# Layer 1: retention queries from the raw rows, the deviation applied to the result, and another order of VectorE's work

**Trace summary.** The page is one execution under the profiler, slowest core; times in us unless marked ns, Lnnn a source line. Parts: engine busy times, 40 slices in busy tenths (PEclk is TensorE's granted clock), DMA queues, the critical chain, the costliest instruction groups (busy, mean ns, idle before and its releaser), DMA issues. The chain is left out here.

```text
span 688.9 us, 9420 instructions; the slowest of 8 cores (685.3 to 688.9 us)
## 1 busy us (share of the span) xinstructions
PE 526.6 (76%) x3488; PEld 287.5 (42%) x3488; DVE 481.0 (70%) x964; ACT 241.6 (35%) x386; POOL 237.8 (35%) x230
## 2 busy tenths in 40 slices
PE   3597989898879989999876257886487896373895
PEld 3343445452634536464524222342232433242463
DVE  1512857679696876969698858887759587645582
ACT  0112343525234342625333048885210651020121
POOL 0200231707127180716174157784110232211341
PEclk9877899999989989999969559998589998678799
DMA  7531020202002010101000068100000000000000
GB/s 202 144 112 32 0 74 1 93 1 98 37 1 92 1 61 2 61 2 61 2 0 1 0 117 263 38 1 0 1 0 1 1 2 1 0 0 1 0 0 31
DMA packets 15459, 26.52 MB, mean 38 GB/s; under 512 B 3845, under 2 KB 9390, under 8 KB 15286
## 3 DMA queue, kind: packets, MB, share of 16 engines
q1 hardware_dynamic: 15414, 25.92, 12.7%
HBM read 24.85 MB, written 1.33 MB: 38 GB/s over the span
## 5 line engine op out<-in xcount | busy, mean ns | idle before, releaser
L443 POOL TENSOR_SCALAR_AFFINE_SELECT pt<-pt 128x1024 f32<-128x1024 f32 x64 | 71.0, 1131 | 164.4 <-ACT pt L527 164.2
L527 ACT ACTIVATE pt<-psum 128x1024 f32<-128x1024 f32 x64 | 62.1, 1023 | 56.4 <-PE psum L684 56.4
L894 DVE TENSOR_REDUCE top<-psum 128x8 f32<-128x264 f32 (+1 forms) x64 | 50.3, 827 | 45.1 <-PE psum L657 44.9
L620 PE MATMUL psum<-wckv,xt 128*128 128x512 f32 x128 | 69.0, 678 | 0.8 <-ACT xt L499 0.8
L620 PEld LDWEIGHTS psum<-wckv,xt 128*128 128x128 f32 x128 | 38.1, 314 | 21.4 <-issue 12.4
L706 PE MATMUL psum<-pt,v 128*32 128x512 f32 x256 | 37.1, 652 | 12.7 <-POOL pt L443 9.7
L1358 POOL TENSOR_TENSOR h<-up,gate 128x512 f32<-128x512 f32 x32 | 40.7, 1290 | 11.9 <-ACT up L1514 11.4
L682 PE MATMUL psum<-qt,kpad 32*128 32x512 f32 x256 | 39.0, 681 | 2.3 <-ACT pt L527 2.3
L652 PE MATMUL psum<-kpad,qt 32*128 32x258 f32 (+3 forms) x512 | 30.3, 351 | 8.9 <-DVE top L894 2.9
L1508 ACT ACTIVATE gate<-psum,sw 128x512 f32<-128x512 f32 (+1 forms) x48 | 33.0, 696 | 10.2 <-PE psum L1476 5.1
L924 DVE STREAM_TRANSPOSE nt<-psum 128x512 f32<-128x512 f32 x32 | 22.6, 706 | 17.1 <-PE psum L706 16.9
(11 more groups left out here) (340 smaller groups left out, 1101.6 us busy)
## 6 DMA issues: line engine op xcount, KB each, us to landing
xin<-in_x SPq DMA_DIRECT2D x8, 512.0 KB, 6.0
ctx_t<-in_ctx_t SPq DMA_DIRECT2D x8, 512.0 KB, 4.6
xres<-in_x_mirrored SPq DMA_DIRECT2D x8, 512.0 KB, 3.7
rot<-in_rot SPq DMA_DIRECT2D x1, 1024.0 KB, 11.1
raw_weight<-in_l0f_down SPq DMA_DIRECT2D x1, 704.0 KB, 6.3
f_raw<-in_l1f_down SPq DMA_DIRECT2D x1, 704.0 KB, 9.8
raw_weight<-in_l0f_gate SPq DMA_DIRECT2D x1, 640.0 KB, 5.4
raw_weight<-in_l0f_up SPq DMA_DIRECT2D x1, 640.0 KB, 4.8
```

The lines of the kernel that those rows point to most:

```text
L443: pool.affine_select(out=p, in_=p, pattern=[[0, 2], [1, S]], compare_op=ALU.is_ge, fill=0.0, base=1, channel_multiplier=-CF).then_inc(mask ...
L527: act.activation(pt[:, n % 2, 2 * i:2 * i + 2, :], quad[:, 2 * i:2 * i + 2, :], ACT.Exp, scale=D ** -0.5)\
L620: last = pe.matmul(KV[:, :], xt[:, k, i:i + CF * (NC - 1) + 1:CF], wckv[:, i, k, :], start=i == 0 and k == 0, stop=i == CF - 1 and k == KT ...
L894: last = dve.tensor_reduce(top[:, t, :, 2 * f:2 * f + 2], quad[:, :, OFF[t]:OFF[t] + 2 * nk].rearrange("p r (e k) -> p r e k", e=2), AX.X, ...
```

**Old kernel.**

- median of 3 runs: 691.33 us (690.88 to 691.43)
- profiled execution, its own time: 690.66 us
- its span, slowest core: 688.9 us
- busy in the span: PE / DVE / ACT / POOL: 526.6 / 481.0 / 241.6 / 237.8 us
- granted TensorE clock, mean over the span, core 3: 0.881
- own-batch block: about 494 to 628 us of the span

**Computes.**

```python
x = x + attn(layernorm(x))          # differential attention, causal
x = x + retention(layernorm(x), ctx)
x = x + fp4_ffn(layernorm(x))

def attn(x):
    q, k, v = x @ Wq.T, x @ Wk.T, x @ Wv.T         # 16 half heads of 16, 8 value heads of 32
    a = softmax(q k * scaling + causal)
    o = (a[0] - lam * a[1]) @ v                    # two softmaxes for each head
    o = o * rsqrt(mean(o * o) + EPS) * (1 - LAMBDA_INIT)
    return o @ Wo.T

def retention(query, ctx):
    q, k, v = query @ Wq, ctx @ Wk, ctx @ Wv
    q, k = xpos(q), xpos(k, inverse)               # rotate pairs of columns
    return ((q @ k.T) * decay_mask) @ v

def fp4_ffn(x): ...                                # weights w_gate, w_up, w_down in blocks of 16, each quantised
```

**Modification.** Normalising a row is subtracting its mean and dividing by its deviation. The change takes the retention queries from the rows before the attention's result is added: `x_raw @ C Wq + o @ (Wo.T C Wq)`, where `C` (`centre`) subtracts the mean. Both products of weights are made on the chip in turns 2 and 3 of the quantised layer, from two more loaded tensors. The division by the deviation is done at the end, on the retention's result, by a scale for each row. The second normalised copy of the rows, its turning and its projection from it are gone; the raw rows are turned at the start of the block instead. VectorE's steps of weight quantising are spread in another order, and the second half's squares are made by VectorE.

```diff
-OWN_LOADS = 16 * (len(OWN_WEIGHTS) + 8)
+OWN_LOADS = 16 * (len(OWN_WEIGHTS) + 10)
...
+                g["centre"], g["d_wo_n"], g["r_wqo"] = g["wg"][:, :, 0:D], g["wu"][:, :, 0:D], g["wd"][:, 0:KT, :]
...
-            ctx_t, early = g["r_ctx_t"], B - 2 * KT
+            ctx_t, early = g["r_ctx_t"], B - 2 * KT - 2
...
-                        if j < KT:
-                            done = pe.matmul(pb[1][:, :], g["r_wk"][:, k, P * j:P * (j + 1)], ctx_t[:, k, :], start=k == 0, stop=k == KT - 1)
+                        if 2 <= j < 4:
+                            f = j - 2
+                            done = pe.matmul(pb[1][:, :], g["r_wk"][:, k, P * f:P * (f + 1)], ctx_t[:, k, :], start=k == 0, stop=k == KT - 1)
                             continue
                         for t in range(2):
-                            c = P * (2 * (j - KT) + t)
-                            done = pe.matmul(pb[1][:, D * t:D * (t + 1)], ctx_t[:, k, c:c + P], g["r_wv"][:, k, :],
+                            if j < 2:
+                                lhs, rhs, c = (g["centre"], g["d_wo_n"])[j], g["r_wq"], P * t
+                            else:
+                                lhs, rhs, c = ctx_t, g["r_wv"], P * (2 * (j - 4) + t)
+                            done = pe.matmul(pb[1][:, D * t:D * (t + 1)], lhs[:, k, c:c + P], rhs[:, k, :],
...
+                    if j < 2:
+                        dst, scale = (g["r_wq"], g["r_wqo"])[j][:, :, :], (1.0, 1.0 - LAMBDA_INIT)[j]
+                        copied = act.activation(dst, pb[1][:, :].rearrange("p (t n) -> p t n", t=KT), ACT.Copy, scale=scale)
+                    else:
+                        copied = act.activation(g["r_parts"][:, j - 2, :], pb[1][:, :], ACT.Copy)
+                    copied.then_inc(ctx_copied.sem, 1)
...
+    sp.dma_start(g["centre"], ins["centre"]).then_inc(g["own_in"], 16)
+    sp.dma_start(g["d_wo_n"], ins["d_wo_n"]).then_inc(g["own_in"], 16)
...
-        x_banks = (0, 3)
+        x_banks, raw_banks, y_bank, rq_bank = 0, 6, 6, 3
...
+            copy_columns(raw_banks, xr_t, raw_turned, raw_copied)
+            copy_columns(x_banks, xt, turned, xt_done)
...
-            copy_weight(0)
-            square(1)
-            copy_weight(1)
-            copy_columns(1, rxt)
-            copy_weight(2)
+            for n in range(3):
+                copy_weight(n)
...
+            def add_queries(k, w, src):
+
+                for f in range(KT):
+                    last = pe.matmul(pb[rq_bank + f][:, :], w[:, k, P * f:P * (f + 1)], src[:, k, :], start=w is g["r_wq"] and k == 0,
+                                     stop=w is g["r_wqo"] and k == KT - 1, skip_group_check=True)
+                return last
+
+            def project_out(k):
+
+                for t in range(TT):
+                    last = pe.matmul(pb[y_bank + t // 2][:, D * (t % 2):D * (t % 2 + 1)], ot[:, k, P * t:P * (t + 1)], g["d_wo"][:, k, :],
+                                     start=k == 0 and t % 2 == 0, stop=k == KT - 1, skip_group_check=True)
+                    if k == KT - 1 and t % 2:
+                        last.then_inc(y_done, 1)
+
+            columns(raw_banks, x, raw_turned)
+            pe.wait_ge(xh_done, 1)
+            columns(x_banks, xh, turned)
...
+                add_queries(k, g["r_wq"], xr_t)
+            pe.wait_ge(ot_done, 1)
+            add_queries(0, g["r_wqo"], ot)
             turn_weight(1)
-
-            for k in range(KT):
-                pe.wait_ge(ot_done, k + 1)
-                for t in range(TT):
-                    last = pe.matmul(pb[3 + t // 2][:, D * (t % 2):D * (t % 2 + 1)], ot[:, k, P * t:P * (t + 1)], g["d_wo"][:, k, :],
-                                     start=k == 0 and t % 2 == 0, stop=k == KT - 1, skip_group_check=True)
-                    if k == KT - 1 and t % 2:
-                        last.then_inc(y_done, 1)
-
-            pe.wait_ge(d_added, 2)
-            columns(1)
-            pe.wait_ge(xt_done, 2 * KT)
-            for f in range(KT):
-                project(pb[3 + f][:, :], g["r_wq"], f, rxt).then_inc(rq_done, 1)
-            turn_weight(2)
+            pe.wait_ge(num_turned, NU)
+            pe.wait_ge(den_turned, NU)
+            project_out(0)
+            pe.wait_ge(ot_done, KT)
+            add_queries(1, g["r_wqo"], ot).then_inc(rq_done, 1)
+            project_out(1)
+            pe.wait_ge(w_copied, 2)
             pe.wait_ge(rot_done, 4)
             for kt in range(TT):
                 bank, c = score_at[kt]
...
                     done = pe.matmul(pb[bank][:, c:c + nq], rk[:, f, P * kt:P * (kt + 1)], rq[:, f, P * kt:S],
                                      start=f == 0, stop=f == KT - 1)
                 done.then_inc(rs_done, 1)
+            turn_weight(2)
...
-            norm(0)
+            def weight(n, *steps):
+
+                for i in steps:
+                    if n and i == 0:
+                        dve.wait_ge(w_step, 9 * n)
+                    nb = raw[n].shape[1] // BLOCK
+                    if i < 7:
+                        fp4_front(dve, (blocks(raw[n], n), ws[:, 0, 0:nb], ws[:, 1, 0:nb], ws[:, 2, 0:nb], blocks(wa, n), blocks(wm, n),
+                                        w_step, 9 * n), steps=(i,))
+                    elif i == 7:
+                        dve.wait_ge(w_step, 9 * n + 7)
+                        fp4_back(dve, blocks(wa, n), blocks(wm, n), ws[:, 1, 0:nb], blocks(raw[n], n), w_step, 9 * n + 7)
+
+            moments(0)
+            normalise()
             products(0, rk_raw[:, 0, :], rk_raw[:, 1, :])
-            weight_front(0, range(1))
+            weight(0, 0)
...
-            weight_front(0, range(1, 7))
+            weight(0, 1, 2, 3, 4, 5, 6, 7)
             turn_den(0)
+            weight(1, 0, 1, 2)
             turn_num(0)
-            weight_back(0)
-            weight_front(1, range(3))
+            weight(1, 3, 4, 5)
             turn_den(1)
+            weight(1, 6)
             turn_num(1)
-            weight_front(1, range(3, 6))
+            weight(1, 7)
+            turn_den(2)
             square_sums(0)
-            turn_den(2)
+            weight(2, 0, 1, 2)
+            turn_num(2)
             rms_norm(0)
-            turn_num(2)
-            weight_front(1, range(6, 7))
-            weight_back(1)
+            weight(2, 3, 4)
             turn_den(3)
             turn_num(3)
+            dve.wait_ge(o_done, KT)
+            dve.tensor_tensor(sq[:, 1, :, :], o[:, 1, :, :], o[:, 1, :, :], ALU.mult).then_inc(sq_done, 1)
             square_sums(1)
+            weight(2, 5, 6)
             rms_norm(1)
-            weight_front(2)
+            dve.wait_ge(rq_done, 1)
+            products(1, pb[rq_bank][:, :], pb[rq_bank + 1][:, :])
             for n in range(2):
                 dve.wait_ge(y_done, n + 1)
                 xr = x[:, 2 * n:2 * n + 2, :]
-                dve.tensor_tensor(xr, xr, pb[3 + n][:, :].rearrange("p (t n) -> p t n", t=2), ALU.add).then_inc(d_added, 1)
+                dve.tensor_tensor(xr, xr, pb[y_bank + n][:, :].rearrange("p (t n) -> p t n", t=2), ALU.add).then_inc(d_added, 1)
+            weight(2, 7)
             dve.wait_ge(d_added, 2)
-            norm(1)
-            weight_back(2)
-            dve.wait_ge(rq_done, KT)
-            products(1, pb[3][:, :], pb[4][:, :])
+            moments(1)
...
+                dve.wait_ge(rstd_done, 2)
                 for t in (2 * n, 2 * n + 1):
                     bank, c = sum_at[t]
                     xr = x[:, t, :]
-                    dve.tensor_tensor(xr, xr, pb[bank][:, c:c + D], ALU.add).then_inc(r_added, 1)
+                    dve.scalar_tensor_tensor(xr, pb[bank][:, c:c + D], rstd[:, t:t + 1], xr, ALU.mult, ALU.add).then_inc(r_added, 1)
...
+        "d_wo": rows(a["L1_attn_Wo"].T), "d_wo_n": rows(a["L1_attn_Wo"]),
+        "centre": rows(np.eye(D, dtype=f) - f(1.0 / D)),
```

More of the change, by code:

```diff
@@ L1497, in copy_ctx @@
                     act.wait_ge(ctx_done.sem, j + 1)
-                    act.activation(g["r_parts"][:, j, :], pb[1][:, :], ACT.Copy).then_inc(ctx_copied.sem, 1)
+                    if j < 2:
[4 more added lines that the diff above has]
+                    copied.then_inc(ctx_copied.sem, 1)
                 def turn(b, first=False, last=False):
@@ L1732, in own_batch @@
         o = sb("d_o", [P, KT, S // 32, 32])
-        sq = sb("d_sq", [P, KT, S // 32, 32])
+        sq = xh[:, :, :].rearrange("p t n -> p (t n)").rearrange("p (f a c) -> p f a c", f=KT, c=32)
+        xr_t = sb("r_x_t", [P, KT, S])
         ms = sb("d_ms", [P, KT, S // 32])
@@ L1743, in own_batch @@
         rv = g["r_parts"][:, KT:2 * KT, :].rearrange("p j n -> p (j n)").rearrange("p (t n) -> p t n", t=TT)
-        rxt = xt
         raw = g["f_raw"]
@@ L1753, in own_batch @@
             (sem(n) for n in ("own_bn", "own_aggr", "own_eps_done", "own_rstd_done", "own_xh_done", "own_turned", "own_xt_done"))
+        raw_turned, raw_copied = sem("r_turned"), sem("r_copied")
```

(53 more changed lines are left out.)

**After the run.** The kernel now needs 1.8% less time.

The changed kernel takes 678.93 us (median of 3 runs, 677.74 to 679.08) against 691.33 us: a ratio of 0.982, 95% interval 0.9803 to 0.9836, so 12.4 us faster. Its profiled execution took 679.08 us, the span of its slowest core (core 5) is 677.4 us.

What follows compares the result with a forecast made beforehand. The prediction took the own block's end to be bound by engines waiting for one another: 691.3 us before, less 23.4 gained there, plus 5 of TensorE waiting for loads, gives 673 us, range 667 to 679.

Steps and rivals of the forecast that it cites:

- the sum: Whole kernel: 691.3 us before, less 23.4 gained in the own block, plus 5 lost in the quantised layer, gives 673.
- the relay behind the attention: End of the own block: VectorE, GpSimd, ScalarE and TensorE mostly wait for one another; queries rotated near 592 instead of 616.8 us.
- the products of weights in turn 2 wait for every own load: Quantised layer, turn 2: TensorE stands some 5 us plus 1.9 of projection, against about 2.5 of slack; taken as 5 us.
- the second output tile is turned about 4 us sooner: Own block: weight zero's last passes (3.5 us) fit VectorE's idle 4.12 us; tile turned at about 586 instead of 589.84.
- from the turned tile through two matmuls of 512 columns, 1.5 us, to the products: Own block, after the second tile: matmuls 1.5 us, products 2.5, rotation 1.3, so queries are rotated near 592.
- scores, adds, weight three's last passes and moments run side by side, and then the decay products: Own block: scores 4.6 us beside VectorE's adds 1.3, passes 3.25, moments 1.8; decay products end near 599 instead of 622.6.
- Forecast gain of the block: Own block: about 23.4 us gained, with the rest after the decay products (5.4 us) as before.
- The stall: Quantised layer, turn 2: TensorE's wait for loads, taken as 5 us; 7 us in the strongest opposite case, 698 us in total.

**Why the prediction came out as it did: direction right, range barely, the gain in the block too large.**

The forecast was 673 us with a range of 667 to 679; measured were 678.93 us and 12.4 us of gain instead of 18.3. That is just inside the range, and one of the three runs, with 679.08 us, lies outside it: the range held by little, and three terms of the sum were wrong.

**The main cause of the outcome.** The gain is the relay behind the attention made short: with the raw rows turned at the start of the block and the division by the deviation moved to the result, the way from the second output tile to the query products fell from 22.3 to 3.3 us (medians of the cores). The own block as a whole fell from 135.2 to 117.7 us. With the raw queries and the deferred division alone, in VectorE's old order, it was 11.5 us shorter than before (way to the products 7.6 us), with only VectorE's order changed 4.5 us (17.3 us), and together 17.5 us. Against it stand 6.3 us in the quantised layer, a wait for loads.

**The step that the products of weights in turn 2 wait for every own load, at a cost of about 5 us: right in its mechanism, 1.3 us too small.** TensorE stood 6.16 us for the last load, and the quantised layer took 92.3 instead of 85.9 us. With the three needed tensors loaded first on a semaphore of their own it took 85.8 us, so the wait is the whole cost; the two more products, and the 0.5 MB more as traffic, cost nothing without it. The forecast had the product at 1.9 us, but behind the standstill it took 3.52 (3.5 to 3.8 on the eight cores), which is more than the 1.3 us missed.

**The step that the second output tile is turned about 4 us sooner (586 instead of 589.84), because weight zero's last passes fit into VectorE's idle 4.12 us: failed.** Its turning ended 96.6 us after the block's start, before it was 96.4. VectorE's gap was idle, but GpSimd was not idle in it: it was masking. Beside VectorE's elementwise passes of the fp4 quantising GpSimd's instructions take longer: four masks took 5.45 instead of 2.45 us, and the second root with its addition took 4.98 instead of 3.10. With the two passes moved behind the root the pair took 3.10 us again, the tile came 1.9 us sooner, and the kernel took 676.65 us. One-input passes do it too: the 0.20 us addition took 0.70 beside a tensor_scalar pass of 0.88 us. VectorE's reduction does not: beside one of 1.61 us (576.58 to 578.19) the first addition took 0.20 us and the first root, begun at 577.70, its 2.92. The Trainium skill has the rule, in "SBUF — State Buffer", section "Who interferes with whom": a VectorE instruction with two SBUF inputs, or in a 2-port performance mode (open to tensor_scalar, not to a reduction on this chip), contends with a GpSimd instruction that reads SBUF, and the loser waits for the whole instruction. The trace agrees for the second root: VectorE's two-input pass of 1.63 us, begun 0.1 us ahead of it, ends at 591.82, and the root, issued at 590.29 and 2.90 us long alone, ends at 594.57, which is 0.15 us short of the end of the pass plus 2.90. It does not for the first: a VectorE multiplication with both inputs in SBUF (579.76 to 580.45) ran inside that root in 0.69 us, its usual time, and held up neither. Some 1.3 us more went to a lower clock of TensorE while the attention's row maxima were taken: from 535 to 541 us core 5 was granted 0.72, where the kernel before had 1.00 in that stretch. The attention sum ended 88.4 us after the block's start, and 87.1 on the seven cores that had no such dip in the kernel that loads the three needed tensors first. What set this dip off was not tried.

**The step from the turned tile through two matmuls of 512 columns, 1.5 us, to the products: mis-sized.** It took 3.3 us. Each of the two float32 matmuls is two instructions in the trace, so there are four. They took 3.24 us on core 5, at a granted clock of 0.59, behind a pause of 4.41 us of TensorE. The same four for the first tile took 1.88 us at 586.23, behind matmuls and no pause, so 0.4 us was missed in the size and the rest in the clock. With the two passes moved behind the root the pause was 2.54 us, and the four took 1.99.

**The step that scores, adds, weight three's last passes and moments run side by side, and then the decay products: right.** From the start of the products to the end of the decay products the forecast has 10.8 us (588.2 to about 599), measured were 10.8 by the median. That hides two groups: 10.2 us on the four cores where the scores took 4.55 us, and 11.4 on the four where they took 6.25, so a slower clock there showed for 1.2 of its 1.7 us.

**The sum.** Forecast gain of the block 23.4 us; less 0.8 at the attention's end (with only VectorE's order changed it came 3.1 us sooner and not 3.8, which the masks may explain, but no run isolated them), 1.3 for the clock under the row maxima, 1.9 for the root, 1.8 for the query matmuls and 0.1 behind the decay products, gives 17.5, as measured. The stall took 6.3 instead of 5. Both misses together are 7.2 us, and the forecast was off by 5.9: by luck, as the runs lie some 1.2 us further apart than the three stretches add up to.

**What stays open.** Why the last block, whose program is the same in all kernels, is granted a lower clock in some of them (62.6 instead of 59.4 us with only VectorE's order changed, 66.7 and 65.1 on two cores with the needed tensors loaded first) was seen but not tried.

**What to carry to other kernels.**

When a value is needed only as a factor of a row, apply it to the result and start the product from the raw rows: the whole chain of moments, root, scale, turn and copy leaves the path (22.3 us became 3.3 here, part of it by VectorE's new order). An idle stretch of VectorE is not free if GpSimd works in it: put VectorE's reductions there and its elementwise passes over SBUF elsewhere, and look at GpSimd's durations before and after. When work moves to an earlier turn, split the wait: load first what it needs, with a semaphore of its own; here one wait for all loads took back 6.3 of the 17.5 us gained.

**What the runs showed of the hardware that was not expected.**

- GpSimd held up: 4.28 instead of 2.92 us for a root over 128x16, 5.45 instead of 2.45 for four masks, each time beside elementwise passes of VectorE. VectorE is slowed too: in the changed kernel the pass that wrote `f_raw` next to the masks took 2.07 instead of 1.76 us.
- A pause of TensorE of 4.41 us was followed by matmuls at a granted clock of 0.59 (3.24 us for four), a pause of 2.54 us by the same four in 1.99.
- The last block's time moved with the granted clock while its program stayed the same: 59.4 us before, 62.6 on all cores with only VectorE's order in the block ahead changed. The stretch at the lower level (0.50, 1.2 GHz) near its end grew from 3.5 to 10.3 us. So 4.5 us gained in one block showed as 2.0 in the total, and one change's worth is better read from the stretch than from the total.
- With the needed tensors loaded first, cores 2 and 3 of the profiled run were granted 0.81 from 635 to 645 us, while core 1, busy all through the same stretch, had 1.00. That run took 677.5 us, as did another with a lower mean clock on cores 6 and 7; the two runs without such a pair took 670.4 and 671.4.
